# Spreading VectorE's work over the block in one attention and narrowing TensorE's tiles in the other

### What is the reference?

```python
# first attention: 16 heads of 64, softmax over 1597 keys (and a second one over 4 more)
q = _split_heads(q_in); k = _split_heads(k_in); v = _split_heads(v_in)
s = jnp.einsum('bhid,bhjd->bhij', q, k) * SCALE
p = jax.nn.softmax(s, axis=-1)
o = jnp.einsum('bhij,bhjd->bhid', p, v)
...
# second attention: 16 heads of 16, softmax over 1601 keys
scores = jnp.einsum("bnhd,bmhd->bhnm", q, k) * scale
attn = jax.nn.softmax(scores, axis=-1)
out = jnp.einsum('bhnm,bmhd->bnhd', attn, v).reshape(B, N, IMAGE_DIM)
...
x = x + _L0_xattn_ref(_layernorm(x), ctx_768, ...)
x = x + _L0_ffn_ref(_layernorm(x), ...)
x = x + _L1_xattn_ref(_layernorm(x), ctx_768, ...)
x = x + _L1_ffn_ref(_layernorm(x), ...)
```

### Which lines change?

In the first attention (`own_sum`) the chunks are shared out anew between the two adders (nine to GpSimd, four to VectorE, instead of seven and six), and VectorE's join of the two sums, its reciprocal (now in four parts of 128 columns) and its multiply stand among the reduces of the next block's looks instead of at the block's end; the spread of the sums stands at look 10 instead of look 8. In the second attention every look and score product, a tile of 128 columns before, is made of four tiles of 32 columns, the shifts are turned with a broadcast of 32 columns instead of a padded tile of 97, and TensorE's program is written out for all blocks instead of looping over three of each four. `places` now leaves out the value products of a block's first steps, which don't exist; `values` has a parameter `part` that no call uses.

```diff
--- before.py
+++ after.py
@@ -677,7 +677,7 @@
     width = P // hp
     own_sum = hp == 2
     keys = ORG if own_sum else CTX
-    narrow = 64 if own_sum else P
+    narrow = 64 if own_sum else 32
     merged = KCH - 1 if own_sum else None
     rounds = hp // 2
     NS = KCH * rounds
@@ -690,10 +690,14 @@
     UNITS = hp * PER_HEAD
     S_BANKS, O_BANK, L_BANKS = 0, 6, (4, 5, 7)
 
-    TAIL_AT = {8: "spread"} if own_sum else {4: "sums", 12: "spread"}
+    TAIL_AT = {10: "spread"} if own_sum else {4: "sums", 12: "spread"}
     INVERT_AT = 3
     ADDERS = 2
-    ADDS = [len(range(a, KCH, ADDERS)) - 1 + (a == (KCH - 1) % ADDERS) for a in range(ADDERS)]
+
+    ADDED_BY = ((0, 2, 3, 5, 6, 7, 9, 10, 12), (1, 4, 8, 11))
+    ADDS = [len(chunks) - 1 + (KCH - 1 in chunks) for chunks in ADDED_BY]
+
+    JOIN_AT, RECIP_AT, NORMALISE_AT = 5, (15, 19, 23, 27), 30
     SCORES = 2 * NS - (merged is not None)
 
 
@@ -723,7 +727,8 @@
     PACE = 0.96
     slots, at = [], 0
     for st in range(AHEAD, last_turn):
-        for k, columns in enumerate((stacks * BLK, stacks * BLK, 4 * BLK * (st % rounds == rounds - 1))):
+        meets = st % rounds == rounds - 1 and st // rounds >= 2 // rounds
+        for k, columns in enumerate((stacks * BLK, stacks * BLK, 4 * BLK * meets)):
             slots.append((at, st, k))
             at += columns
     places = {}
@@ -734,9 +739,13 @@
     spread_step = next(st for (st, _), ks in places.items() for k in ks if items[k][0] == "spread")
     turn_step = {items[k][1]: st + (where > 1) for (st, where), ks in places.items() for k in ks if items[k][0] == "turn"}
 
+    def adder(c):
+        return next(a for a in range(ADDERS) if c in ADDED_BY[a])
+
     def added(c):
 
-        return ADDS[c % ADDERS] if c == merged else max(1, c // ADDERS)
+        a = adder(c)
+        return ADDS[a] if c == merged else max(1, ADDED_BY[a].index(c))
 
     with ExitStack() as ctx:
         def sb(n, shape, dt=F32):
@@ -747,7 +756,7 @@
         vst = sb("vst", [P, 2, KCH, P])
         probs = sb("probs", [P, ring, 2, BLK])
         peaks = sb("peaks", [P, hp * TPB, QUARTERS])
-        shifts = sb("shifts", [P, hp * TPB, 1 if own_sum else shift + 1], BF16)
+        shifts = sb("shifts", [P, hp * TPB], BF16)
         spread_sums = sb("spread_sums", [P, BLK])
 
         if own_sum:
@@ -771,12 +780,12 @@
 
         def add_chunk(engine, ops, a, k, n):
 
-            c = min(a + ADDERS * (k + 1), KCH - 1)
+            c = ADDED_BY[a][min(k + 1, len(ADDED_BY[a]) - 1)]
             engine.wait_ge(probs_ready, n * NS + c + 2)
             if k == 0:
 
                 engine.wait_ge(spread_ready, n + 1)
-                first = probs[:, a % ring]
+                first = probs[:, ADDED_BY[a][0] % ring]
             else:
                 engine.wait_ge(sums_added[a], n * ADDS[a] + ADDS[a] + k)
                 first = sums[a]
@@ -809,14 +818,12 @@
                 pool.wait_ge(prepared, 2)
                 nc.gpsimd.memset(kst[shift:shift + 1, :, :, last_stack, keys:], 0.0).then_inc(ones_set, 1)
             else:
-                nc.gpsimd.memset(shifts[:], 0.0).then_inc(prepared, 1)
-                pool.wait_ge(prepared, 1)
                 nc.gpsimd.memset(kst[shift:shift + 1, :, :, last_stack, :], 1.0).then_inc(ones_set, 1)
             pool.wait_ge(ones_set, 1)
             if not own_sum:
 
                 nc.gpsimd.memset(outs[:], 1.0).then_inc(prepared, 1)
-                pool.wait_ge(prepared, 2)
+                pool.wait_ge(prepared, 1)
                 nc.gpsimd.memset(mem.w1[:], 0.0).then_inc(mem.w1_zeroed, 1)
                 pool.wait_ge(mem.w1_zeroed, 1)
 
@@ -876,8 +883,8 @@
                     j, t, quarter = i // PER_HEAD, i // QUARTERS % TPB, i % QUARTERS
                     at = PIECES[quarter]
                     for m0 in range(0, P, narrow):
-                        query = bass.ds(b * BLK + t * P, P) if narrow == P else slice(b * BLK + t * P + m0, b * BLK + t * P + m0 + narrow)
-                        ins = nc.tensor.matmul(ps[m0:m0 + narrow, bank, 0:PIECE], qst[0:p1_rows, par, j, 0, query],
+                        query = b * BLK + t * P + m0
+                        ins = nc.tensor.matmul(ps[m0:m0 + narrow, bank, 0:PIECE], qst[0:p1_rows, par, j, 0, query:query + narrow],
                                                kst[0:p1_rows, par, j, 0, at:at + PIECE], start=True, stop=True)
                     ins.then_inc(look_ready, 1)
                 elif kind == "sums":
@@ -888,12 +895,8 @@
 
                     pe.wait_ge(shifts_ready, m * hp + i + 1)
                     for t in range(TPB):
-                        if own_sum:
-                            ins = nc.tensor.matmul(ps[shift:P, bank, t * P:(t + 1) * P],
-                                                   shifts[:, i * TPB + t, :].to_broadcast([P, P - shift]), mem.identb[:], start=True, stop=True)
-                        else:
-                            ins = nc.tensor.matmul(ps[0:shift + 1, bank, t * P:(t + 1) * P],
-                                                   shifts[:, i * TPB + t, :], mem.identb[:], start=True, stop=True)
+                        ins = nc.tensor.matmul(ps[shift:P, bank, t * P:(t + 1) * P],
+                                               shifts[:, i * TPB + t:i * TPB + t + 1].to_broadcast([P, P - shift]), mem.identb[:], start=True, stop=True)
                     ins.then_inc(turned, 1)
 
             def scores(st, q, par, b, n, first=False):
@@ -927,17 +930,19 @@
                                                start=(w == 0), stop=(w == stacks - 1))
                 ins.then_inc(scores_ready, 1)
 
-            def values(c, par, n):
+            def values(c, par, n, part=None):
                 k = P if c == merged else rows_of(c, CTX)
+                cols = slice(0, BLK) if part is None else slice(part * (BLK // 2), (part + 1) * (BLK // 2))
                 pe.wait_ge(probs_ready, n * NS + (c + 1) * rounds + 1)
                 if c == 0:
 
                     pe.wait_ge(out_copied, n + 1)
                 for j in range(hp):
                     slot = (c * rounds + j // 2) % ring
-                    ins = nc.tensor.matmul(ps[width * j:width * (j + 1), O_BANK, :], vst[0:k, par, c, width * j:width * (j + 1)],
-                                           probs[0:k, slot, 0 if c == merged else j % 2, :], start=(c == 0), stop=(c == KCH - 1))
-                ins.then_inc(values_done, 1)
+                    ins = nc.tensor.matmul(ps[width * j:width * (j + 1), O_BANK, cols], vst[0:k, par, c, width * j:width * (j + 1)],
+                                           probs[0:k, slot, 0 if c == merged else j % 2, cols], start=(c == 0), stop=(c == KCH - 1))
+                if part != 0:
+                    ins.then_inc(values_done, 1)
 
             def turn_sums(bank, n):
 
@@ -990,19 +995,15 @@
                     item(k, 0, 0, 0, first=True)
             pe.wait_ge(stacked[0], 16 * loads)
             pe.wait_ge(ones_set, 1)
-            pe.wait_ge(prepared, 4 if own_sum else 2)
+            pe.wait_ge(prepared, 4 if own_sum else 1)
             for st in range(AHEAD):
                 for q in range(2):
                     scores(st, q, 0, 0, 0, first=True)
             with pe.Fori(0, groups // 2) as i:
                 for par in range(2):
                     g = i * 2 + par
-                    if narrow == P:
-                        with pe.Fori(0, BLOCKS - 1) as b:
-                            whole_block(par, b, par, b + 1, g * BLOCKS + b)
-                    else:
-                        for b in range(BLOCKS - 1):
-                            whole_block(par, b, par, b + 1, g * BLOCKS + b)
+                    for b in range(BLOCKS - 1):
+                        whole_block(par, b, par, b + 1, g * BLOCKS + b)
 
                     pe.wait_ge(stacked[1 - par], (i + 1 + par) * (16 * loads))
                     whole_block(par, BLOCKS - 1, 1 - par, 0, g * BLOCKS + BLOCKS - 1)
@@ -1023,7 +1024,7 @@
                                         ALU.max).then_inc(look_reduced, 1)
                 if k % PER_HEAD == PER_HEAD - 1:
                     dve.wait_ge(look_reduced, m * UNITS + k + 1)
-                    nc.vector.tensor_reduce(shifts[:, j * TPB:(j + 1) * TPB, 0 if own_sum else shift:1 if own_sum else shift + 1], peaks[:, j * TPB:(j + 1) * TPB],
+                    nc.vector.tensor_reduce(shifts[:, j * TPB:(j + 1) * TPB], peaks[:, j * TPB:(j + 1) * TPB],
                                             AX.X, ALU.max, negate=True).then_inc(shifts_ready, 1)
 
             def invert(n):
@@ -1032,10 +1033,19 @@
                 src = ps[:, bank_of("sums", 0), :].rearrange("p (q j r) -> p q j r", q=TPB, j=hp)[:, :, :, 0]
                 nc.vector.reciprocal(by_query[:], src).then_inc(recip_done, 1)
 
+            def join(n):
+
+                for a in range(ADDERS):
+                    dve.wait_ge(sums_added[a], n * ADDS[a] + 2 * ADDS[a])
```

(36 more changed lines are left out.)

### Where does the old version spend its time?

How to read it: one execution, slowest core, us unless ns; L and a number is a source line. 1 busy time by engine, 2 the same in 40 slices (tenths; PEclk the granted TensorE clock), 3 DMA queues, 4 the chain that set the end, 5 groups by cost and what they waited for, 6 DMA issues and landing times. The chain is left out here.

```text
span 2614.2 us, 43563 instructions
## 1 busy us (share of the span) xinstructions
PE 2313.7 (89%) x14266; PEld 1122.5 (43%) x14266; DVE 1953.0 (75%) x3309; ACT 1141.9 (44%) x1312; POOL 648.9 (25%) x329
## 2 busy tenths in 40 slices
PE   7997899999999999999989956999989999998907
PEld 4463444444444444444466631333333333355405
DVE  5635798888888888888825756888877888854583
ACT  2121444444444444444411111666666666612551
POOL 0001344444444444444411102000000000050240
PEclk9998999999999999999989975999999999998958
DMA  5423202020202020200010009004012000010000
GB/s 185 162 77 81 45 1 57 1 57 1 56 1 57 1 57 1 56 1 1 1 37 13 13 13 141 1 0 57 0 18 40 0 1 0 1 36 1 0 0 33
DMA packets 58669, 85.22 MB, mean 33 GB/s; under 512 B 8284, under 2 KB 41410, under 8 KB 58532
## 3 DMA queue, kind: packets, MB, share of 16 engines
q1 hardware_dynamic: 53178, 76.45, 12.4%
q10 hardware_dynamic: 5354, 6.74, 1.5%
HBM read 46.50 MB, written 24.09 MB: 27 GB/s over the span
## 5 line engine op out<-in xcount | busy, mean ns | idle before, releaser
L1022 DVE TENSOR_REDUCE a_peaks<-ps 128x1 f32<-128x400 f32 (+1 forms) x2144 | 1111.9, 569 | 237.7 <-PE ps L880 221.9
L1112 ACT ACTIVATE a_probs<-ps 128x1024 f32<-128x1024 f32 x802 | 798.8, 1022 | 693.4 <-PE ps L925 607.9
L880 PE MATMUL ps<-a_kst,a_qst 128*64 128x400 bf16 (+1 forms) x3200 | 725.7, 348 | 112.6 <-DVE a_peaks L1022 62.1
L925 PE MATMUL ps<-a_qst,a_kst 128*64 128x512 bf16 (+5 forms) x3914 | 756.1, 386 | 8.9 <-DMA a_vst<-values 5.3
L938 PE MATMUL ps<-a_probs,a_vst 128*64 128x512 f32 (+2 forms) x3328 | 670.3, 606 | 0.0
L880 PEld LDWEIGHTS ps<-a_kst,a_qst 128*64 128x64 bf16 (+2 forms) x3200 | 238.6, 107 | 622.8 <-DVE a_peaks L1022 347.6
L925 PEld LDWEIGHTS ps<-a_qst,a_kst 128*64 128x64 bf16 (+3 forms) x3914 | 276.3, 109 | 250.5 <-issue 58.5
L789 POOL TENSOR_TENSOR a_sums<-a_sums,a_probs 128x1024 f32<-128x1024 f32 x128 | 314.7, 2459 | 246.2 <-ACT a_probs L1112 246.2
L938 PEld LDWEIGHTS ps<-a_probs,a_vst 128*64 128x64 f32 (+2 forms) x3328 | 165.2, 123 | 132.4 <-issue 84.8
L826 POOL TENSOR_TENSOR attn<-a_outs,a_spread_sums 128x512 f32 x16 | 20.2, 1264 | 685.9 <-ACT a_spread_sums L1122 685.9
L789 DVE TENSOR_TENSOR a_sums<-a_sums,a_probs 128x1024 f32<-128x1024 f32 x128 | 189.2, 1478 | 0.8 <-ACT a_probs L1112 0.8
(11 more groups left out here) (255 smaller groups left out, 1967.1 us busy)
## 6 DMA issues: line engine op xcount, KB each, us to landing
a_qst<-qs_attn SPq DMA_DIRECT2D x44, 256.0 KB
a_vst<-values SPq DMA_DIRECT2D x12, 768.0 KB
a_kst<-keys SPq DMA_DIRECT2D x36, 200.0 KB
keys<-ks SPq DMA_DIRECT2D x8, 800.0 KB, 3.4
values<-vs SPq DMA_DIRECT2D x12, 512.0 KB, 2.6
a_qst<-queries SPq DMA_DIRECT2D x18, 256.0 KB
values<-vc SPq DMA_DIRECT2D x12, 256.0 KB, 2.0
queries<-f_qc SPq DMA_DIRECT2D x24, 128.0 KB, 2.0
```

Source lines behind the costliest of these rows:

```text
L880: ins = nc.tensor.matmul(ps[m0:m0 + narrow, bank, 0:PIECE], qst[0:p1_rows, par, j, 0, query], kst[0:p1_rows, par, j, 0, at:at + PIECE], st ...
L925: ins = nc.tensor.matmul(ps[m0:m1, S_BANKS + 2 * (st % 2) + q, :], kst[0:rows, par, j, stack, c * P + m0:c * P + m1], qst[0:rows, par, j, ...
L1022: nc.vector.tensor_reduce(peaks[:, j * TPB + t, quarter:quarter + 1], ps[:, bank, 0:PIECE], AX.X, ALU.max).then_inc(look_reduced, 1)
L1112: nc.scalar.activation(probs[0:k, st % ring], ps[0:k, S_BANKS + 2 * (st % 2):S_BANKS + 2 * (st % 2) + 2, :], ACT.Exp, scale=scale).then_in ...
```

### What were the times without the change?

| | |
|---|---|
| median of 3 runs | 2618.17 us (2618.16 to 2624.53) |
| the profiled execution | 2616.06 us, span 2614.2 us |
| busy: PE (TensorE) | 2313.7 us, 89% of the span |
| busy: DVE (VectorE) | 1953.0 us, 75% |
| busy: ACT (ScalarE) | 1141.9 us, 44% |
| busy: POOL (GpSimd) | 648.9 us, 25% |

### Faster or slower?

Change in run time: +3.0%.

The kernel became slower: 2696.5 us (2695.74 to 2699.7), against 2618.16 us before; ratio 1.0301, 95% interval 1.0276 to 1.0325.

What follows compares the result with a forecast made beforehand. The prediction took TensorE to set the pace in both attentions. From 2618 us it took 35 us for the first attention and 45 us for the second, giving 2538 us, range 2505 to 2585.

Steps and rivals of the forecast that it cites:

- TensorE bounds both attentions: Both attentions: TensorE sets the pace, being busy 9 tenths and more there.
- In the first attention the pieces fit between the looks, so most of the slack is won: First attention: join, reciprocals and multiply go between looks, two adds to GpSimd; at most 42 us, 35 us counted.
- The 28.9 us that I estimated for a block's products: First attention: TensorE's products of one block at full clock, leaving at most 1.3 us a block to win.
- The clock: First attention, block's end: after TensorE's 1.94 us wait its clock falls; a value product takes 1.92 us, others about 1.0.
- The second attention wins 45 us from equal tile widths: Second attention: losses where 128-column tiles meet 32-column ones go, 0.25 us x 14 x 16 blocks = 56 us, 45 counted.
- Issue should do: Second attention: instruction issue keeps up with four times the products; small tiles took 34 ns each, 42 ns are available.
- The rival I named: Second attention: four 32-column tiles don't run side by side or instructions come late; 186 us lost, about 2770 us; slower 0.07.

### Why was the prediction wrong?

I forecast 2538 us, 80 us faster, and the kernel took 2696.5 us, 78 us slower. The main cause is where the change puts work within a block, not which work it does. One multiply on VectorE stands ahead of the last look (a score product made only for its maximum), and TensorE's looks, turns of the shifts and spreads of the sums stand at places that one other line of the diff shifted. With these two steps undone and all the rest of the change kept, the kernel took 2577.9 us, 119 us less than with the change and 1.5% less than the kernel before.

**"TensorE bounds both attentions": right as far as the runs show.** The losses below were read as waits of TensorE, and each time such a wait was taken away the time fell.

**"In the first attention the pieces fit between the looks, so most of the slack is won" (35 us counted): wrong, this step failed.** The stage lost 56 us instead of winning 35: with only the second attention changed the kernel took 2640.2 us, and with the whole change 2696.5. I looked at the piece that would go (1.94 us of waiting at the block's end) and not at what would stand behind each new piece. The turn of the shifts needs the last look's reduce; the change puts the normalising multiply just ahead of it:

```profile
1258.81 1.59 DVE L1051 TENSOR_TENSOR qs_attn<-qs_attn,a_recip 128x512 f32 x1
...
1260.91 0.17 DVE L1027 TENSOR_REDUCE a_shifts<-a_peaks 128x4 bf16<-128x16 f32 x1
...
1261.14 0.30 PE L898 MATMUL ps<-identb,a_shifts 128*64 128x128 bf16 x2 [1.49 <-DVE a_shifts L1027]
```

TensorE waits 1.49 us in every block. With the multiply alone moved behind that reduce the kernel took 2657.3 us, 39 us less.

A second thing I left out is how long VectorE's operations take beside GpSimd's: the multiply 1.59 us instead of 0.70, the first add 2.97 us instead of 1.22. That add began at 1276.47 us, 0.47 us after a GpSimd add of 2.36 us, and ended 1.08 us after it; as it takes 1.22 us alone, it was held almost to the end of GpSimd's add and then ran. GpSimd's next add, which began while it ran, took 3.22 us. The Trainium skill says so ("SBUF — State Buffer", section "SBUF: two separate sides": the port pair of VectorE and GpSimd is an exclusive lock, held for a whole instruction, also against VectorE operations with two SBUF inputs); the trace agrees. I had priced the adds at their time alone. Of the multiply's 1.59 us, 0.70 are its own and 0.89 come from meeting a GpSimd add; moving it took both away, and no run tells the place from the collision. Fewer adds on GpSimd are no cure, though: with the adds shared out as before the change, so that GpSimd had two fewer, VectorE's adds were still held (one took 2.92 us), and the kernel took 2771.8 us, 75 us more. With the pieces placed as the change has them, the larger share for GpSimd is a good step; VectorE would otherwise be too full.

The rest of that step's arithmetic failed too. Even with both steps undone the usual block took 31.75 us, no shorter than a block at full clock before (31.57 us): TensorE's waits were 1.7 us a block against 1.8 before. The old places were worth 32.38 - 31.75 = 0.63 us of the block and the multiply 33.88 - 32.38 = 1.50 us, which with 0.18 us for all the rest makes the 2.3 us from 31.57 to 33.88. The 28.9 us that I estimated for a block's products had no row; a full-clock block less its wait was 31.57 - 1.94 = 29.6 us. VectorE, which I put at over 90% busy in this stage, was at 87 to 88% before and 80 to 81% after.

**The clock: right in kind, small.** Before, TensorE's granted clock fell after the long wait in about every second block: blocks of 33.25 us (granted 0.95) among blocks of 31.57 us (granted 1.00). As the mean of 30 was 32.35 us, (32.35 - 31.57) x 30 = 23 us hung on it. After the change it stayed at 1.00 in most stretches of this stage, and that was won; the new waits, 3.43 us a block against 1.94, and the shifted places took more. The clock is also all that the stage gains when both steps are undone: three blocks longer than the usual one instead of 14 of 30, and 986.7 us instead of 1000.5 between the first and the last mark. I also gave the block before as 30.2 us. This was a miscount: 30 multiplies in the row have 29 intervals, (1269.9 - 332.6) / 29 = 32.3 us. The error did not decide the sign, but it hid that blocks came in two lengths.

**"The second attention wins 45 us from equal tile widths": the mechanism right, the sum wrong, and this step failed too.** With only the second attention changed the kernel took 20 us more than the kernel before. From the value products to the next look now pass 0.87 us instead of 1.00, and with only the second attention's places put back a steady block took 37.6 us instead of 40.56: 3.0 x 16 = 47 us, as counted, of which longer blocks, told below, took back about 20. The Trainium skill ("TensorEngine Tiling (Array Packing)", "Key Properties") has the rule that a change of tiling mode drains TensorE; the trace agrees, at 0.1 us ahead of the value products and 0.15 us behind them.

What I passed over is the one line in `places` that stops counting value products of a block's first steps. It stood at nothing in my sum. It puts the spread ahead of the first scores of a step instead of behind the second scores of the step before, and a turn behind the scores of its step instead of ahead; ScalarE copies each only after that step's exponentials, and TensorE waits 1.08 and 0.80 us for the copies, and 0.39 us for exponentials. The block took 40.87 us. With the old places in the second attention alone the kernel took 2643.5 us, 53 us less, some 44 of them in this stage. The waits named make 2.3 of the 3.3 us a block that came back; that fewer looks in a block's first steps crowd the later ones may be the rest, which is not shown.

**"Issue should do": half right.** Four tiles in 0.17 us are issued without loss. Their supply is not always: while the next group's data are loaded, blocks are 7 to 11 us longer, three instead of one, with TensorE waiting up to 7.64 us in straight-line code, the DMA engines being busy throughout that wait, for nothing that the profile shows. Writing the program out with the large tiles made no difference (2614.7 us, one long block), so the two additional long blocks take the many small tiles and the loads together.

That these are waits for the fetch of instructions is inferred and stays open: the instruction queue moved 2.83 MB instead of 1.82, but none of its recorded packets took over 1.9 us, and none is recorded during the wait of 7.64 us. The Trainium skill ("Runtime: NRT & Kernel Launch", "Instruction fetch mechanics") calls sequential fetch hidden by the pace of issue and a taken branch the costly case; for the written-out large tiles, which had no additional long block, the trace agrees; if the waits of the small tiles beside the loads are fetch, it doesn't agree there, and the measurement decides. The additional long blocks cost 26.9 - 12.7 = 14 us with the change: the sum over three blocks of what each has above 40.87 us (10.6, 6.9, 9.4), less the one of before (53.29 - 40.56).

**The rival I named** (small tiles that don't run side by side, 2770 us) did not occur; the kernel was slower for another reason. A chance of 0.07 for slower was too small for a diff that moves dependent work on three engines.

### What carries over to other kernels?

When work is spread into the gaps of a pipeline, ask of each place what stands directly behind it and who waits for that: a multiply of 1.6 us ahead of a reduce which the bottleneck engine needs cost 1.5 us in every block more than the same multiply one place later. Read every line of a diff that computes an order, even one that only seems to tidy it, and list which dependent operations change sides; here it was worth about 44 us in one stage and 26 us in the other. Price an operation by its duration beside what will run with it, and undo a change's steps one at a time before dropping it: two of them hid a gain of 1.5%.

### What did the runs show of the hardware that I had not expected?

- VectorE's two-input fp32 add of 1024 columns took 2.97 us beside a GpSimd add and 1.22 us alone; its multiply took 1.59 us beside one and 0.70 us alone. Its reduces from PSUM kept their pace of about 0.5 us each all the while.
- A change between 128-column and 32-column tiles cost TensorE 0.1 us ahead of the 32-column products and 0.15 us behind them; four 32-column tiles of one look took 0.17 us, as one tile of 128 columns did.
- Straight-line code of small tiles was held up by up to 9.6 us at a time while loads kept the DMA engines busy (7.64 us at once after the change); written out with large tiles, a quarter as many products, it had only the one long block of the kernel before, in which TensorE waited up to 6.4 us.
